# Turning the rank-16 activations by VectorE's square blocks instead of by ScalarE and TensorE, in a layer with looked-up low-rank terms

## The diff under test

VectorE reads the 32 x 256 values straight from ps_a with four transposes of 32x32 blocks (two blocks each) into the SBUF tile `a_turned`, and adds the two halves from there. ScalarE's copy, the two TensorE transposes and their turn of ps_b are gone; ps_a is given back by VectorE's last transpose. `take_a` is split in two functions; near the start `take_a(0)` stands two operations earlier, and the two parts of unit 1 stand around the making of `last_w` and `left_w`. `make_x_lo(6, 1)` stands before the one-hot of set 4 and two chunks of row products instead of behind them. The last tile has three parts, of 512, 256 and 256 columns; the third is summed in ps_a.

```diff
@@ -74,8 +74,7 @@
 TURNS_A = ("at0", "at1", "lt0", "at2", "lt1", "lt2", "at3", "lt3", "at4", "lt4", "at5", "lt5", "at6", "lt6", "at7", "lt7")
-TURNS_B = ("rank", "rows0", "rows1", "a0", "a1", "a2", "ent0", "ent1", "a3", "a4", "rows2", "a5", "ent2", "ent3", "a6",
-           "ent4", "a7", "ent5")
+TURNS_B = ("rank", "rows0", "rows1", "ent0", "ent1", "rows2", "ent2", "ent3", "ent4", "ent5")
@@ -98,6 +97,13 @@
+def parts_of(n):
+    last = n == TILES - 1
+    return ((0, BANK), (BANK, 3 * BANK // 2), (3 * BANK // 2, OUT_F)) if last else ((0, BANK), (BANK, OUT_F))
 def piece_of(u, h):
...
@@ -276,7 +282,15 @@
-        stores = [16 * (TILES // 2), 16 * (TILES // 2 + HALVES - 1)]
+        stores = [16 * (TILES // 2), 16 * (TILES // 2 + len(parts_of(TILES - 1)) - 1)]
+        def sums_of(n, part):
+            if len(parts_of(n)) > HALVES and part == HALVES:
+                return ps_a[:, 0:BANK // 2]
+            c0, c1 = parts_of(n)[part]
+            return main_ps[n % MAINS][:, c0:c1]
@@ -347,9 +361,9 @@
             t = tile_at(n)
-            for half in range(HALVES):
-                o = slice(half * BANK, (half + 1) * BANK)
-                sp.wait_ge(evacuated, n + 1 + half)
+            for part, (c0, c1) in enumerate(parts_of(n)):
+                o = slice(c0, c1)
+                sp.wait_ge(evacuated, n + 1 + part)
                 sp.dma_start(out[t * P:(t + 1) * P, o], out_sb[:, n % 2, o]).then_inc(stored[n % 2], 16)
@@ -500,14 +514,8 @@
-            def copy_at(u):
-                act.wait_ge(bank_a_filled, turn_a(f"at{u}") + 1)
-                if u >= 1:
-                    act.wait_ge(bank_b_filled, turn_b(f"a{u - 1}") + 1)
-                act.activation(at_sb[:, :], at_ps, ACT.Copy).then_inc(bank_a_taken, 1)
             def first_part(u):
-                act.wait_ge(bank_b_taken, turn_b(f"a{u}") + 1)
+                act.wait_ge(a_known, u + 1)
                 act.activation(a_parts[:, UT * u:UT * (u + 1), 0, :], a_all[:, UT * u:UT * (u + 1), :],
...
@@ -574,14 +581,12 @@
             spread_a(0)
-            copy_at(1)
             first_part(1)
...
             make_x_hi(3, 1)
-            copy_at(2)
             act.wait_ge(shared_lo, 2)
...
@@ -704,13 +704,24 @@
-            def take_a(u):
+            def turn_a_values(u):
                 t0, t1 = UT * u, UT * (u + 1)
-                dve.wait_ge(bank_b_filled, turn_b(f"a{u}") + 1)
-                dve.tensor_reduce(a_all[:, t0:t1, :], a_ps.rearrange("p t (h r) -> p t r h", h=2), axis=AX.X,
-                                  op=ALU.add).then_inc(bank_b_taken, 1)
-                dve.wait_ge(bank_b_taken, turn_b(f"a{u}") + 1)
+                dve.wait_ge(bank_a_filled, turn_a(f"at{u}") + 1)
+                at = at_ps.rearrange("r (t q s) -> r t q s", t=UT, s=2 * R)
+                last = P // (2 * R) - 1
+                for q in range(last + 1):
+                    to = a_turned[q * 2 * R:(q + 1) * 2 * R, :, :]
+                    dve.transpose(out=to, in_=at[:, :, q, :]).then_inc(at_turned if q < last else bank_a_taken, 1)
+                dve.wait_ge(at_turned, last * (u + 1))
+                dve.wait_ge(bank_a_taken, turn_a(f"at{u}") + 1)
+                dve.tensor_tensor(a_all[:, t0:t1, :], a_turned[:, :, 0:R], a_turned[:, :, R:2 * R],
+                                  ALU.add).then_inc(a_known, 1)
+                dve.wait_ge(a_known, u + 1)
+            def spread_values(u):
+                t0, t1 = UT * u, UT * (u + 1)
                 if u >= 2:
@@ -740,6 +751,10 @@
                                   ALU.subtract).then_inc(info_ready, 1)
+            def take_a(u):
+                turn_a_values(u)
+                spread_values(u)
@@ -768,11 +783,11 @@
-            def evacuate_with_sums(n, o, turn):
+            def evacuate_with_sums(n, from_psum, o, turn):
                 dve.wait_ge(tile_done, turn + 1)
...
                 dve.wait_ge(stored[n % 2], 16 * (n // 2))
-                dve.tensor_tensor(out_sb[:, n % 2, o], main_ps[n % MAINS][:, o], brought_sums[n % UT][0][:, o],
+                dve.tensor_tensor(out_sb[:, n % 2, o], from_psum, brought_sums[n % UT][0][:, o],
                                   ALU.add).then_inc(evacuated, 1)
@@ -832,10 +847,11 @@
             make_x_lo(2, 0)
+            take_a(0)
             make_w_lo(7)
...
             make_x_lo(2, 1)
-            take_a(0)
+            turn_a_values(1)
             dve.wait_ge(shared_hi, 1)
@@ -843,7 +859,7 @@
                                      ALU.mult, ALU.add).then_inc(shared_lo, 1)
-            take_a(1)
+            spread_values(1)
             make_x_lo(3, 0)
@@ -885,9 +901,9 @@
             row_products(2, range(4, 6))
+            make_x_lo(6, 1)
             make_onehot(4)
             row_products(2, range(6, CHUNKS))
-            make_x_lo(6, 1)
             row_products(3, range(0, 2))
@@ -909,10 +925,10 @@
             sum_brought(0)
-            evacuate_with_sums(TILES - 2, slice(0, OUT_F), TILES - 2)
+            evacuate_with_sums(TILES - 2, main_ps[(TILES - 2) % MAINS][:, :], slice(0, OUT_F), TILES - 2)
             sum_brought(1)
-            for half in range(HALVES):
-                evacuate_with_sums(TILES - 1, slice(half * BANK, (half + 1) * BANK), TILES - 1 + half)
+            for part, (c0, c1) in enumerate(parts_of(TILES - 1)):
+                evacuate_with_sums(TILES - 1, sums_of(TILES - 1, part), slice(c0, c1), TILES - 1 + part)
             dve.wait_ge(longest_ready, 1)
@@ -1000,13 +1016,6 @@
-            def turn_at(u):
-                pe.wait_ge(bank_a_taken, turn_a(f"at{u}") + 1)
-                my_bank_b(f"a{u}")
-                for j in range(UT):
-                    done = pe.transpose(a_ps[:, j, :], at_sb[:, j * P:(j + 1) * P], ident[0:2 * R, 0:2 * R])
-                done.then_inc(bank_b_filled, 1)
             def pack_who(s):
@@ -1053,24 +1062,24 @@
-            def base_step(t, half, k, start=False, stop=False):
+            def base_step(t, part, k, start=False, stop=False):
                 u, j = ORDER[t // UT], t % UT
-                x, o = slice(j * P, (j + 1) * P), slice(half * BANK, (half + 1) * BANK)
-                to = main(t, half)
+                x, o = slice(j * P, (j + 1) * P), slice(*parts_of(t)[part])
+                to = sums_of(t, part)
                 pe.matmul(to, x_hi[:, u % RING, k, x], w_hi[:, k, o], start=start, stop=False)
...
-            def base(t, ks, start=False, halves=range(HALVES), stop=True):
+            def base(t, ks, start=False, parts=None, stop=True):
...
                 for k in ks:
-                    for half in halves:
-                        done = base_step(t, half, k, start and k == 0, stop and k == KC - 1)
+                    for part in range(len(parts_of(t))) if parts is None else parts:
+                        done = base_step(t, part, k, start and k == 0, stop and k == KC - 1)
                 return done
@@ -1112,18 +1121,21 @@
                         pe.wait_ge(evacuated, UT * u + j - MAINS + 1)
+                if u == UNITS - 1:
+                    pe.wait_ge(bank_a_taken, len(TURNS_A))
                 for j in range(UT):
-                    for half in range(HALVES):
+                    for part, (c0, c1) in enumerate(parts_of(UT * u + j)):
+                        half = c0 // BANK
                         q = slice((j * HALVES + half) * LEFT, (j * HALVES + half + 1) * LEFT)
-                        pe.matmul(main(UT * u + j, half), low_t[q, low_of % LOW_RING, UT * P:NLT], left_w[q, :],
-                                  start=starts[j], stop=stop)
+                        pe.matmul(sums_of(UT * u + j, part), low_t[q, low_of % LOW_RING, UT * P:NLT],
+                                  left_w[q, c0 - half * BANK:c1 - half * BANK], start=starts[j], stop=stop)
...
                 u, j = ORDER[t // UT], t % UT
-                for half in range(HALVES):
-                    done = pe.matmul(main(t, half), low_t[:, u % LOW_RING, j * P:(j + 1) * P],
-                                     last_w[:, half * BANK:(half + 1) * BANK], start=False, stop=stop)
+                for part, (c0, c1) in enumerate(parts_of(t)):
+                    done = pe.matmul(sums_of(t, part), low_t[:, u % LOW_RING, j * P:(j + 1) * P],
+                                     last_w[:, c0:c1], start=False, stop=stop)
                 return done
@@ -1139,17 +1151,14 @@
             first_tiles(6)
-            turn_at(0)
             rank_a(1)
             first_tiles(7)
-            turn_at(1)
             turn_low(0)
...
             last_of(1, stop=True).then_inc(tile_done, 1)
-            turn_at(2)
             turn_low(1)
...
@@ -1217,8 +1222,8 @@
                 else:
-                    for half in range(HALVES):
-                        base(t1, range(0, KC), halves=range(half, half + 1)).then_inc(tile_done, 1)
+                    for part in range(len(parts_of(t1))):
```

(15 more changed lines are left out.)

## The program it belongs to

```python
base = x @ W_base.T + b_base          # x: 2048 x 1024, W_base: 1024 x 1024, all float32
a = x @ A.T                           # A: 16 x 1024
user_part = einsum('bor,br->bo', B_user[user_indices], a)   # B_user: 1250 x 1024 x 16
item_part = einsum('bor,br->bo', B_item[item_indices], a)   # B_item: 1250 x 1024 x 16
common_part = a @ W_common.T          # W_common: 1024 x 16
return base + 2.0 * (user_part + item_part + common_part)
```

## Where the time went without the edit

| what | value |
|---|---|
| time, median of 3 runs | 227.22 us (224.45 to 228.79) |
| time of the profiled execution | 224.5 us |
| its span | 222.8 us |
| busy: PE, DVE, ACT, POOL | 216.7, 179.6, 57.9, 83.2 us |
| PE's idle time that ends with another engine | 1.6 us (low part of x, once), 1.2 us (first memset, at the start) |
| step from one 512-column matmul to the next, in the chain of waits | 0.23 us |
| one 32x256 copy by ScalarE out of ps_a (L507), x8 | 358 to 375 ns |
| one 128x64 add by VectorE out of ps_b (L711), x8 | mean 223 ns |
| last matmul starts; last take-out by VectorE (512 columns) | 219.20 us; 219.62 us, 0.69 us long |
| last indirect add of looked-up sums to the output issued | 211.77 us |

### Its profile

One profiled execution on the slowest core, in us unless ns is written; L12 is line 12 of the kernel. 1 busy time (PEld: TensorE's weight loads), 2 busy tenths in 40 slices (PEclk: granted clock), 3 DMA queues, 4 the chain that ended last, 5 costly groups with the idle time before them and its releaser, 6 DMA issues.

```text
span 222.8 us, 3028 instructions
## 1 busy us (share of the span) xinstructions
PE 216.7 (97%) x1113; PEld 172.7 (78%) x1113; DVE 179.6 (81%) x251; ACT 57.9 (26%) x95; POOL 83.2 (37%) x88
## 2 busy tenths in 40 slices
PE   7999999999999999999999799999999999999994
PEld 7887877878778788778887577878777788878882
DVE  1799986899999899959969879999999959396411
ACT  3688517441210520302103121040020801010000
POOL 6010470054324521416725432443543563761220
PEclk9999999999999999999999999999999999999999
DMA  6999979987769776797999998865566789891451
GB/s 213 385 404 380 256 236 413 312 282 260 284 220 307 287 287 209 238 321 252 245 376 345 328 296 324 327 259 174 197 219 238 224 305 230 250 226 66 108 132 47
DMA packets 15551, 58.28 MB, mean 262 GB/s; under 512 B 4564, under 2 KB 4948, under 8 KB 11548
## 3 DMA queue, kind: packets, MB, share of 16 engines
q0 software_dynamic: 8224, 35.83, 49.1%
q1 hardware_dynamic: 7024, 21.73, 27.4%
q10 hardware_dynamic: 288, 0.52, 0.7%
HBM read 65.77 MB, written 11.53 MB: 347 GB/s over the span
## 4 chain that ended last, share of the span: by engine, by line
PE 86%; DMA 5%; DVE 4%; issue 2%; POOL 1%; POOLq 0%; DVEq 0%
PE main_ps L1061 20%; PE main_ps L1063 19%; PE main_ps L1062 19%; DMA rows<-table,fetch 5%; PE main_ps L1090 4%; PE main_ps L1125 4%; PE ps_a L998 3%; PE ps_a L999 3%; PE main_ps L1104 3%; DVE acc L748 3%; PE main_ps L1100 3%; PE main_ps L979 2%; PE main_ps L1118 1%; PE ps_b L1007 1%; PE ps_a L1048 1%
## 5 line engine op out<-in xcount | busy, mean ns | idle before, releaser
L400 POOL DMA_INDIRECT rows<-table,fetch x48 | 63.6, 1324 | 106.0 <-DVE acc L748 83.0
L748 DVE SCALAR_TENSOR_TENSOR acc<-rows,a_entry,acc 128x1024 f32<-128x1024 f32 x75 | 96.3, 1284 | 7.0 <-DMA rows<-table,fetch 4.8
L1061 PE MATMUL main_ps<-w_hi,x_hi 128*128 128x512 f32 x224 | 89.2, 398 | 0.0
L1063 PE MATMUL main_ps<-w_hi,x_lo 128*128 128x512 f32 x224 | 87.4, 390 | 0.0
L1062 PE MATMUL main_ps<-w_lo,x_hi 128*128 128x512 f32 x224 | 87.3, 390 | 0.0
L1063 PEld LDWEIGHTS main_ps<-w_hi,x_lo 128*128 128x128 f32 x224 | 42.0, 188 | 9.1
L1061 PEld LDWEIGHTS main_ps<-w_hi,x_hi 128*128 128x128 f32 x224 | 42.1, 188 | 8.3
L1062 PEld LDWEIGHTS main_ps<-w_lo,x_hi 128*128 128x128 f32 x224 | 42.1, 188 | 8.0
L748 DVE SCALAR_TENSOR_TENSOR x_lo_raw<-rows,a_entry,x_lo_raw 128x1024 f32<-128x1024 f32 x15 | 19.3, 1285 | 6.3 <-DMA rows<-table,fetch 5.9
L538 ACT ACTIVATE out_sb<-main_ps 128x1024 f32<-128x1024 f32 x14 | 14.3, 1024 | 36.8 <-PE main_ps L1063 34.2
L492 ACT ACTIVATE x_hi<-x_lo_raw 128x1024 fp32r<-128x1024 f32 (+2 forms) x18 | 16.7, 944 | 24.4 <-DMA x_lo_raw<-x_t 24.3
(11 more groups left out here) (116 smaller groups left out, 155.2 us busy)
## 6 DMA issues: line engine op xcount, KB each, us to landing
out<-out_sb SPq DMA_DIRECT2D x15, 512.0 KB, 6.8
x_lo_raw<-x_t SPq DMA_DIRECT2D x14, 512.0 KB, 8.6
w_lo_raw<-w_t SPq DMA_DIRECT2D x7, 512.0 KB, 7.9
x_lo_raw<-x_t SPq DMA_DIRECT2D x3, 256.0 KB, 6.2
rows<-table,fetch POOLq DMA_INDIRECT x48, 8.9
w_lo_raw<-w_t ACTq DMA_DIRECT2D x2, 256.0 KB, 3.9
set_sums<-acc SPq DMA_DIRECT2D x1, 512.0 KB, 7.6
out<-out_sb SPq DMA_DIRECT2D x2, 256.0 KB, 2.2
```

What stands on the lines that cost most here:

```text
L400: pool.indirect_dma_start(out=rows[:, n % SLOTS, :], out_offset=None, in_=table_chunks, in_offset=bass.IndirectOffsetOnAxis(ap=fetch[:, s, ...
L748: return dve.scalar_tensor_tensor(to, rows_r, a_r, to, ALU.mult, ALU.add)
L1061: pe.matmul(to, x_hi[:, u % RING, k, x], w_hi[:, k, o], start=start, stop=False)
L1063: return pe.matmul(to, x_lo[:, u % RING, k, x], w_hi[:, k, o], start=False, stop=stop)
```

## Forecast, written ahead of the run

TensorE was taken to bound the kernel, busy 216.7 of 222.8 us; of a possible 5.4 us, 1.2 up to unit 7, 0.4 for the last turn and 0.4 to 0.7 at the end remained: 2.3 us, so 224.4 us, range 221.4 to 227.2.

## On the chip

Slower: a run takes 1.6% more time than it did.

The changed kernel takes 229.03 us in the median (228.04 to 232.46), the kernel before 225.39 us beside it: a ratio of 1.0161 with a 95% interval of 1.0111 to 1.0211. It is slower by about 3.6 us. The ratios leave out executions over 1.5% above the fastest of the same kernel while the medians are over all of them, so a ratio here need not be the quotient of two medians. The profiled execution took 229.12 us, its span is 227.3 us against 222.8 us. PE is busy 215.0 us (before 216.7), DVE 187.4 us (before 179.6), ACT 54.5 us.

A forecast was written before the change was run, and what follows sets the result against it.

The forecast's parts named there:

- The earlier low part of unit 6: Low part of x for unit 6 made sooner on VectorE: can take away TensorE's one wait of 1.64 us.
- TensorE's side of the sum: Two transposes leave TensorE's queue eight times: 0.43 us for a turn, 3.4 us for eight.
- the wait that it foresaw near the start: At unit 2 TensorE, some 0.9 us sooner, waits 1 to 2 us for VectorE to free bank ps_a.
- its net gain of 2.3 us: Whole kernel: about 1.2 us up to unit 7's low part, 0.4 for the last turn, 0.4 to 0.7 at the end.
- its last term: End of the kernel, last take-out and store with quarters: 0.4 to 0.7 us gained.
- VectorE's price of a turn: Four transposes and one add replace one reduction of 0.22 us on VectorE: 0.6 to 0.9 us more per unit.
- VectorE would be no later: At unit 7 the low part is ready at 150.6 us, TensorE asks at 151.8; VectorE's gathered-row waits take up its added work.
- strongest way to the other side: VectorE's added 6 us not taken up by its waits; low parts of units 5 and 7, last gathered sums late: 229 us.

## Review

### Why the prediction was wrong

The forecast was 224.4 us, a little faster; measured were 229.03 us against 225.39 us, 1.6% slower.

The main cause is the time that the turn takes on VectorE. With the turn alone put into the kernel it ran at 1.0264 of the time before. With three of the four transposes left out of each unit but the first, the changed kernel fell from a ratio of 1.0161 to 1.0056, some 2.4 of the 3.6 us. The earlier low part of unit 6 alone made no difference (1.0004), and with the last tile put back into two halves the changed kernel was no faster (1.0185). One measurement stands against it and stays open: the change without the turn was 1.0119 in four runs that spread over 4 us, though its trace was the shortest of all and showed one wait of 0.69 us.

**TensorE's side of the sum held.** The prediction took 0.43 us for each pair of transposes out of TensorE's queue. Between the a of unit 3 (54.02 us before, 57.55 us after) and the turn of its small operands (67.48 and 70.54 us) the changed kernel's lag fell from 3.53 to 3.06 us, 0.47 us for one turn. Two readings of the prediction were a little off: three pairs and not two (1.3 and not 0.9 us) leave the queue before the wait that it foresaw near the start, and its net gain of 2.3 us takes the upper end of its last term.

**The term that was mis-sized is VectorE's price of a turn.** It was put at 0.6 to 0.9 us by the price of one reduction (0.22 us); the stretch of unit 3's a on VectorE grew from 1.37 to 2.66 us, 1.29 us. Four transposes start 0.27 us apart, the add waits for the last of them, and the cast behind it took 0.34 instead of 0.18 us. The Trainium skill (VectorE: DVE Perf Modes, "Rules for kernel authors") calls VectorE's transpose the fastest for 32x32 within a bank; no run here compares engines on one block, and for the whole turn it was not so: 1.05 us of VectorE's queue against 0.43 us of TensorE's and a ScalarE copy of 0.37 us.

**The step that failed is that VectorE would be no later.** The prediction held that unit 7's low part would be ready at 150.6 us as before, VectorE's waits for gathered rows taking up the added work, and so only limited what TensorE could keep. In fact these waits only shrank from 10.7 to 10.1 us, and that low part began at 154.08 us instead of 149.39 us. TensorE, which had 1.2 us of room there before, ran into VectorE at four places: 2.38 us for the PSUM bank ps_a, 2.28 us for unit 7's low part, 1.21 and 1.48 us for the values of a that two sets of gathered rows need. The delay also went back and forth: VectorE was 3.04 us late by the turn of unit 3 (62.66 against 59.62 us), having itself waited 1.33 and 0.55 us for values packed by the late TensorE, where it had waited 0.58 us. The prediction's strongest way to the other side, added work that VectorE's waits don't take up, with 229 us, is what happened.

**The clock was left out.** The wait for the bank was foreseen at 1 to 2 us and was 2.38 us; behind it TensorE ran at half clock for about 3.4 us. In the table of starts the lag grows from 1.97 to 3.52 us there: 1.55 us beyond the wait itself. The Trainium skill (TensorE: Matmul & The Clock Gate, "Part 1") says that the clock follows how busy the engine has been and has two levels; this trace agrees, with 0.51 granted close behind the wait and 1.00 before and after. The clock is not the main cause: with the last tile in halves and the rest of the change in place, two executions had a mean granted clock of 1.00 and still took 227.05 and 227.71 us, against 224.25 us for the kernel before.

**That one wait is not the whole.** With the turn of unit 1's small operands, the step that waited for the bank, put two k-steps later, the first wait went and TensorE was 3.48 us earlier; by unit 7 that was 1.36 us, the half clock came behind the wait there, and the time was 1.0149 of before. What is won on TensorE ahead of a wait for VectorE is lost in it, so it is VectorE's work that has to go.

**The earlier low part of unit 6 gained nothing alone.** The prediction credited 1.64 us for it as if independent of the rest. Alone it measured 1.0004, since VectorE then waits 3.56 us for x and TensorE's wait reappears at unit 7. With the turn on VectorE and this low part in its old place, TensorE waits 5.5 us for unit 6 in the trace (ratio 1.0264); with the turn and the earlier low part, the last tile still in halves, that wait is gone and the ratio is 1.0185. The intervals of these two overlap, so a gain in time is likely but not shown.

**The quarters**, the last tile's two parts of 256 columns, cost 48 x 0.12 = 5.76 us on TensorE for 5.44 us before, and the stretch from the last matmul's start to the end of the span shrank from 3.6 to 3.0 us: 0.3 us gained in the trace, where 0.4 to 0.7 us were put down. Alone, they measured 1.0046, which the trace does not explain, as it does not explain the 1.0119 of the kernel with the quarters and the earlier low part but no turn; that share stays open.

### What to carry to other kernels

When work moves from the engine with the highest busy share to one that feeds it, price it as time in the feeder's queue (count of instructions times their start-to-start step, with the wait before the first user), and check at every later hand-over how far the feeder is ahead: here it was 1.2 us. A gain at one such point is kept only until the next, so look at the last hand-over first. Look at the granted clock behind each long wait, too: behind one of 2.38 us here, the lower clock cost TensorE another 1.55 us at that place.

### What the runs showed of the hardware

- Four VectorE transposes of 32x64 float32 from PSUM take 0.24 us each and start 0.27 us apart, 1.05 us in all.
- Matmuls of 256 columns, each with its own load of 128x128 weights, start 0.12 us apart, those of 512 columns 0.227 us apart: halving the columns cost 6% on the stretch, not more.
- Not every wait of such a length is followed by a lower clock: behind the 2.38 us the granted clock fell, behind the 2.28 us at unit 7 of the same execution it did not (1.00 granted from 155.4 to 160 us); in the kernel with the first wait taken away it did fall behind unit 7's wait of 2.23 us (0.60 granted from 154 to 158 us), and in the kernel with the last tile in halves it stayed at 1.00 behind a first wait of 2.43 us (41 to 46 us) and fell behind unit 7's (0.82 from 156 to 162 us).
- The cast behind the add took 0.18 us in the kernel before in all eight units, and 0.34 us in units 3 to 7 of the changed one, on the same shapes; what stretches it was not tested.
